# The low parts of the stacked queries, keys and relative terms on Pool instead of VectorE

## The chip, the cores and the metric

The kernel runs on one core of a Trainium2 chip, and the metric is the device time of one execution in microseconds (us). The program drives five instruction queues: TensorE (PE, with its weight loads shown as PEld), VectorE (DVE), ScalarE (ACT), GpSimd (POOL) and SyncE (SP, which issues the loads and stores and a few moves between tiles). Each queue is strictly in order: an instruction that waits for a semaphore holds up everything behind it on its engine.

## The reference, cut to what matters

Two transformer blocks run one after the other on 8 images of 16 x 16 tokens with 192 channels. Both have windowed attention (windows of 14 x 14, 12 heads of 16 channels) and a hidden layer of 768. Block 0 uses a rotary embedding, block 1 relative positions.

```
x -> layer norm -> windows (14 x 14, padded) -> q, k, v = xn @ w_qkv + b
block 0: q, k = rotate(q, k)                    scores = (q * 0.25) . k
block 1: scores = (q * 0.25) . k + q . Rh[row difference] + q . Rw[column difference]
out = softmax(scores) @ v;  x = x + proj(out);  x = x + fc2(gelu(fc1(layer norm(x))))
```

The kernel holds queries, keys and relative terms as two numbers of the matmul's reduced type (fp32r): a high part, which is the value rounded to that type, and a low part, which is the value minus its high part. One matmul over both parts then gives the product nearly in full precision.

## The kernel before, in words

Everything lies in SBUF; one image's 256 tokens are two tiles of 128 rows. Work is placed on a grid of steps, one step for each head of each image, so that an image is 12 steps and several images overlap. Two tables give the step at which each piece of image i is issued, counted from step 12 i: `USES` (L183) for what goes through the three shared PSUM banks and `WORK` (L193) for the rest. Each engine walks the steps and issues its own share of what is due. Within a step VectorE issues the row maximum of a head (`head_max`, L659), then what empties banks, then its pieces of `WORK`; Pool issues its pieces in the order of its own dictionary `work` (L1055).

The pieces around the change, for image i:

- `stats` (VectorE, L511 and L518), `inv_std` (Pool, L1002 and L1006) and `xn` (L324) normalise the tokens. In block 0 images 0 and 1 have their `xn` on VectorE, images 2 to 7 on Pool; in block 1 all on Pool. TensorE transposes `xn` (use `x`, L1127 and L1128), ScalarE and VectorE split the result into XH and XL (L840, L524, L525), and TensorE projects (L1138).
- VectorE adds the bias (QK, L538). In block 0 the rotation follows: cosine half on VectorE (L549), sine half on Pool (L1016), their sum on VectorE (L557). In block 1 TensorE makes the relative terms (L1184), and VectorE shifts them by four predicated copies (L608) and takes bounds from them (L618 to L627, L635).
- ScalarE writes the high parts for token tile t (`hi0`, `hi1` for queries and, in block 1, relative terms; `hk0`, `hk1` for keys; L840 from L863 to L869).
- The low parts are `stack_low` (L577): `lk0` and `lk1` are one subtraction each for keys (L583, 128 x 192); `lo0` and `lo1` are one for queries (L586, 128 x 192), in block 1 a second one for relative terms (L589, 128 x 336), and in `lo1` of block 1 a third, small one (L596, 128 x 36). Each of the four pieces counts `e.lo` up by one.
- TensorE transposes the stacks (`k0`, `q0` and so on, L1200) and waits there for all four: `pe.wait_ge(e.lo, 4 * i + 4)` (L1189). VectorE's next QK waits for them too (L532).
- `xb` (Pool, L1030) adds a bias to X for the residual that VectorE adds later (L690).

In `WORK`, block 0 has `lk0` at step -22 and `lo0`, `lo1`, `lk1` at -21. The `xn` of image i + 1 stands at -33, which is step -21 of image i, and its transpose `x` at -32, which is -20, where `k0` of image i stands as well, behind it. In block 1 `lo0` is at -22 and the other three at -21, `xn` of image i + 1 at -26, and `xb` of image i - 3 at -17. The first steps of block 1's attention (up to -16 of image 0) are issued in pieces between the images of block 0's hidden layers.

Of the kernel before, what the change touches and what calls it, by code (L numbers as in the profile page):

```python
# [6 lines left out]
ALU = mybir.AluOpType  # L7
ACT = mybir.ActivationFunctionType
AX = mybir.AxisListType.X
F32 = mybir.dt.float32  # L10
# [4 lines left out]
B, H, W, C = 8, 16, 16, 192  # L15
NH, HD = 12, 16
WS = 14
# [35 lines left out]
def build(nc, x, rope_cos, rope_sin, layers, consts, out):  # L53

    ctx = ExitStack()
    with ctx:
# [40 lines left out]
        QK = sb("QK", [128, 2, 2 * C])  # L97
        QKab = sb("QKab", [128, 4, 2 * C])
        QKa, QKb = QKab[:, 0:2, :], QKab[:, 2:4, :]
# [160 lines left out]
        def hi_done(l, i, t, keys):  # L260

            return 4 * i + HI[l].index(f"hk{t}" if keys else f"hi{t}") + 1
# [51 lines left out]
        def heads(ap, n=NH):  # L314
            return ap.rearrange("p (h d) -> p h d", h=n)
# [100 lines left out]
        def _(dve):  # L416
# [157 lines left out]
                v.tensor_tensor(VE[i % NVB][0:NE, :, 0:HD], heads(misc(l, "ve", i)[0:NE, 0:C]),  # L574
                                heads(b_qkv[l][0:NE, 2 * C:]), ALU.add).then_inc(e.ve, 1)

            def stack_low(l, i, t, keys):  # L577

                e = E[l]
                src, qs = (QKa, QS0) if l == 0 else (QK, QS)  # L580
                dve.wait_ge(e.hi, hi_done(l, i, t, keys))
                if keys:
                    last = v.tensor_tensor(KS[:, t, :, 32:48], heads(src[:, t, C:]), KS[:, t, :, 0:16].bitcast(F32),  # L583
                                           ALU.subtract)
                else:
                    last = v.tensor_tensor(qs[:, t, :, 16:32], heads(src[:, t, 0:C]), qs[:, t, :, 0:16].bitcast(F32),  # L586
                                           ALU.subtract)
                    if l == 1:
                        last = v.tensor_tensor(  # L589
                            qs[:, t, :, 96:96 + 2 * WS].rearrange("p h (a j) -> p a h j", a=2),  # L590
                            G[:, 2 * t:2 * t + 2, :, 0:WS],
                            qs[:, t, :, 64:64 + 2 * WS].bitcast(F32).rearrange("p h (a j) -> p a h j", a=2),
                            ALU.subtract)
                    if l == 1 and t == 1:
                        dve.wait_ge(e.qrel, i + 1)
                        last = v.tensor_tensor(qs[:, 1, :, 124:127], Mr, qs[:, 1, :, 92:95].bitcast(F32), ALU.subtract)  # L596
                last.then_inc(e.lo, 1)

            def shift(i, k):


# [99 lines left out]
            def attention(l, steps_):  # L701
# [8 lines left out]
                def image_tokens(i):  # L710
                    if l == 0 and i < DVE_TOKENS:
# [4 lines left out]
                        "sh0": lambda i: shift(i, 0), "sh1": lambda i: shift(i, 1),  # L716
                        "sh2": lambda i: shift(i, 2), "sh3": lambda i: shift(i, 3),
                        "bounds": bounds, "qrel": bound_rows, "sums": padding_sums,
                        "lo0": lambda i: stack_low(l, i, 0, False), "lk0": lambda i: stack_low(l, i, 0, True),
                        "lo1": lambda i: stack_low(l, i, 1, False), "lk1": lambda i: stack_low(l, i, 1, True),  # L720
                        "ew0": lambda i: edge_weights(i, 0), "ew1": lambda i: edge_weights(i, 1)}
                empty = {"x": lambda i: split_low(e, NA, i, misc(l, "x", i)),
                         "qk0": lambda i: queries_keys(l, i, 0), "qk1": lambda i: queries_keys(l, i, 1),
# [273 lines left out]
        def _(pool):  # L997
# [24 lines left out]
            def residual_bias(e, i, bias, done):  # L1022
# [7 lines left out]
                    last = g.tensor_tensor(XB[:, t, :], X[:, 2 * i + t, :], bias[:], ALU.add)  # L1030
                last.then_inc(e.xb, 1)

            def clear(l):

                if l == 0:
                    for b in (KS, KM[0]):
                        g.memset(b[:].bitcast(F32), 0.0)
                    for p in range(2):
                        g.memset(mneg[p][:], 0.0)
                        g.memset(WrT[p][:], 1.0)  # L1040
                        g.memset(PET[p][:], 0.0)
                    for p in range(NVB):
                        g.memset(VE[p][:], 0.0)
                else:
                    pool.wait_ge(E[0].kqT, len(KQ_ENGINE[0]) * B)
                g.memset(QS[:].bitcast(F32), 0.0).then_inc(S.cleared, 1)

            def attention(l, steps_):
                e = E[l]

                def image_tokens(i):
                    if l or i >= DVE_TOKENS:
                        normalised_tokens(pool, g.tensor_scalar, e, NA, i)

                work = {"inv_std": lambda i: inv_std(e, NA, i, l),  # L1055
                        "xn": image_tokens, "sine": sine_half,
                        "xb": lambda i: residual_bias(e, i, b_p[l], e.x1)}
                for step in steps_:
# [489 lines left out]
```

## Time and profile before

| what | value |
|---|---|
| median of 3 runs | 646.7 us (646.5 to 653.1) |
| the profiled execution: its own time | 648.72 us |
| the profiled execution: span of the trace | 646.6 us |
| busy: PE, DVE, ACT, POOL | 83%, 66%, 49%, 28% of the span |
| mean granted TensorE clock | 0.914 of full speed |

The stages by the trace: start and block 0's attention to about 260 us, block 0's hidden layers with block 1's first steps among them to about 345 us, block 1's attention to about 570 us, and block 1's hidden layers to the end. A busy share is an average over these stages. Rows of the timeline merge neighbouring instructions of one line; the bracket behind a row is the idle time before it on its engine and what ended it.

### The profile page before, as it was taken

The page shows a single profiled execution, that of the slowest core. Times are in us where ns is not written, and L with a number is a line of the kernel's source. Part 1 is how long each engine was busy: PE and PEld are TensorE (multiplying, and loading weights), DVE is VectorE, ACT ScalarE, POOL GpSimd, SP SyncE. Part 2 cuts the span into 40 slices and gives each one's busy share as a digit, 9 for nine tenths or more (in the row PEclk, how much of TensorE's full clock was granted, in tenths as well). Part 3 has the DMA queues.
Part 4 walks back from the last instruction along what each step waited for, and adds up shares of the span by engine and source line. Part 5 has one row for each costly group of instructions (what it writes and reads, how often), then busy time and mean ns, then how long its engine had stood idle before and what let it go on. Part 6 is the DMA issues. An engine that isn't in the chain of part 4 may idle for free. (4 is left out here: it accounts for less than half of the span.)

```text
span 646.6 us, 13003 instructions
## 1 busy us (share of the span) xinstructions
PE 534.9 (83%) x4638; PEld 471.0 (73%) x4638; DVE 427.9 (66%) x1067; ACT 317.9 (49%) x696; POOL 179.0 (28%) x233
## 2 busy tenths in 40 slices
PE   2476977997978987879988889889798988769995
PEld 1465966786867866779887777778676767569995
DVE  6897796866968745345564997877878685245530
ACT  0121352625536654443544677675776777533331
POOL 7243342506322003131342134040422000012220
PEclk9978697978979976779998799898999999879999
DMA  7300042000000000000000000000000000000001
GB/s 200 87 21 2 1 118 60 3 2 2 2 1 2 3 2 1 1 1 2 1 2 0 1 3 4 1 3 2 2 3 2 2 2 3 3 2 13 25 26 36
DMA packets 11118, 10.43 MB, mean 16 GB/s; under 512 B 3729, under 2 KB 9521, under 8 KB 11057
## 3 DMA queue, kind: packets, MB, share of 16 engines
q1 hardware_dynamic: 9328, 6.80, 3.9%
q10 hardware_dynamic: 1728, 2.81, 1.6%
q8 instruction: 39, 0.64, 0.4%
q14 instruction: 23, 0.18, 0.1%
HBM read 7.76 MB, written 1.57 MB: 14 GB/s over the span
## 5 line engine op out<-in xcount | busy, mean ns | idle before, releaser
L901 ACT ACTIVATE PTb<-ps 98x392 f32<-98x392 f32 x192 | 92.4, 492 | 76.3 <-PE ps L1269 75.3
L659 DVE TENSOR_REDUCE mneg<-ps 98x2 f32<-98x392 f32 x192 | 106.7, 559 | 30.6 <-PE ps L1216 29.6
L1269 PE MATMUL ps<-QT,KM 128*98 128x196 f32 x384 | 81.7, 299 | 13.3 <-DMA QT<-mT 11.6
L1216 PE MATMUL ps<-KM,QT 128*98 128x196 f32 x384 | 75.7, 280 | 16.0 <-DVE mneg L659 12.3
L1138 PE MATMUL ps<-QT,WF 128*128 128x256 f32 x480 | 70.2, 310 | 6.1 <-DVE QT L525 6.1
L1138 PE MATMUL ps<-WQ,XH 128*128 128x384 f32 (+2 forms) x320 | 66.9, 322 | 7.4 <-DVE XH L525 3.7
L1138 PEld LDWEIGHTS ps<-QT,WF 128*128 128x128 f32 x480 | 67.0, 215 | 8.0 <-DVE QT L525 7.5
L1269 PEld LDWEIGHTS ps<-QT,KM 128*98 128x98 f32 x384 | 54.8, 174 | 20.8 <-DMA QT<-mT 14.9
L1216 PEld LDWEIGHTS ps<-KM,QT 128*98 128x98 f32 x384 | 51.9, 172 | 24.0 <-issue 15.8
L324 POOL TENSOR_SCALAR xn<-X,mva,rstda 128x192 f32<-128x192 f32 (+1 forms) x56 | 59.9, 1081 | 1.1
L1138 PEld LDWEIGHTS ps<-WQ,XH 128*128 128x128 f32 (+2 forms) x320 | 52.0, 192 | 10.6 <-DVE XH L525 4.8
L1016 POOL TENSOR_TENSOR QKab<-QK,sin_t 128x192 f32<-128x192 f32 x32 | 26.5, 856 | 107.5 <-DVE QK L538 107.5
L840 ACT ACTIVATE KM<-ps 64x512 fp32r<-64x512 f32 x64 | 37.8, 591 | 36.1 <-PE ps L1200 35.6
L1288 PE MATMUL ps<-PTb,V 98*17 98x196 f32 x768 | 45.2, 356 | 3.8 <-ACT PTb L901 2.8
L1200 PE MATMUL ps<-ident,QS 128*128 128x128 f32 x288 | 43.9, 282 | 2.3 <-DVE V L565 1.5
L1030 POOL TENSOR_TENSOR XB<-X,b_p 128x192 f32<-128x192 f32 x32 | 22.6, 726 | 81.9 <-DVE X L690 81.9
L840 ACT ACTIVATE QT<-ps 128x512 fp32r<-128x512 f32 x72 | 41.9, 597 | 6.3 <-PE ps L1200 3.2
L1002 POOL TENSOR_SCALAR vepsa<-mva 128x2 f32<-128x2 f32 x16 | 10.7, 667 | 122.2 <-DVE mva L518 122.1
L608 DVE COPY_PREDICATED raw<-shm,raw 128x1008 f32<-128x1008 int32 (+3 forms) x32 | 40.7, 1271 | 2.4 <-ACT raw L840 1.9
L976 ACT ACTIVATE PTb<-ps,b 128x256 f32<-128x256 f32 x48 | 20.2, 471 | 39.7 <-PE ps L1138 39.7
L324 DVE TENSOR_SCALAR xnm<-X,mvm,rstdm 128x192 f32<-128x192 f32 x64 | 26.6, 477 | 17.7 <-POOL rstdm L1006 17.7
L1200 PEld LDWEIGHTS ps<-ident,QS 128*128 128x128 f32 x288 | 32.9, 145 | 6.5 <-issue 5.3
(155 smaller groups left out, 1085.5 us busy)
## 6 DMA issues: line engine op xcount, KB each, us to landing
X<-in_x SPq DMA_DIRECT2D x8, 94.5 KB
out<-OT SPq DMA_DIRECT2D x8, 94.5 KB
W<-in_w ACTq DMA_DIRECT2D x1, 576.0 KB, 5.8
W<-in_w SPq DMA_DIRECT2D x1, 576.0 KB, 6.3
raw<-in_w ACTq DMA_DIRECT2D x1, 384.0 KB, 3.6
raw<-in_w ACTq DMA_DIRECT2D x2, 192.0 KB, 4.9
raw<-in_w SPq DMA_DIRECT2D x1, 384.0 KB, 4.2
raw<-in_w SPq DMA_DIRECT2D x2, 192.0 KB, 5.1
```

Of the source, the lines that this page charges most:

```text
L324: last = tensor_scalar(dst, X[:, 2 * i + t, c0:C], b.mv[:, t, 0:1], b.rstd[:, t:t + 1], ALU.subtract, ALU.mult)
L608: v.copy_predicated(G[:, :, :, 0:w], shm[:, :, k:k + 1].unsqueeze(2).broadcast_to([128, 4, NH, w]), G[:, :, :, s:s + w]).then_inc(e.sh, 1)
L659: v.tensor_reduce(mneg[i % 2][0:CH, 0:2, m], bank[0:CH, 0:2 * NM].rearrange("p (t k) -> p t k", t=2), AX, ALU.max, negate=True).then_inc(e ...
L840: return a.activation(dst, src, ACT.Copy)
L901: a.activation(PT[:, n % (2 * GROUP), :], ps[0:CH, ST_BANK + h % 2, 0:2 * NM], ACT.Exp).then_inc(e.pexp, 1)
L1016: last = g.tensor_tensor(heads(QKb[:, t, :], 2 * NH)[:, :, half * k:half * k + half], heads(QK[:, t, :], 2 * NH)[:, :, half - half * k:HD ...
L1030: last = g.tensor_tensor(XB[:, t, :], X[:, 2 * i + t, :], bias[:], ALU.add)
L1138: last = mm(o, w_ if flip else x_, x_ if flip else w_, start=n == 0, stop=n == 4)
L1200: last = T(misc(l, u, i)[:, NT * m + 128 * t:NT * m + 128 * t + 128], src.bitcast(F32), ident[:])
L1216: last = mm(ps[0:CH, S_BANK + h % 2, NM * t:NM * t + NM], q[:, CH * t:CH * t + CH], KM[p][:, h, 0:NM], start=True, stop=True)
L1269: last = mm(o, KM[p][:, h, CH * c:CH * c + CH], q[:, 0:NM], start=True, stop=True)
L1288: last = mm(block_o[32 * j:32 * j + HD + 1, 0:NM], V01[i % NVB][:, c, GROUP * k + j, :], PT[:, (n + j) % (2 * GROUP), NM * c:NM * c + NM], ...
```

## The change

`stack_low` moves as it is from VectorE's program to Pool's: its four or five subtractions are issued as `g.tensor_tensor` in place of `v.tensor_tensor`, with the same tiles, the same semaphores and the same steps. In Pool's dictionary the four pieces stand ahead of `inv_std`, `xn`, `sine` and `xb`, so within a step they are issued first.

```diff
 (VectorE's program)
-            def stack_low(l, i, t, keys):
-
-                e = E[l]
-                src, qs = (QKa, QS0) if l == 0 else (QK, QS)
-                dve.wait_ge(e.hi, hi_done(l, i, t, keys))
...
-                        "lo0": lambda i: stack_low(l, i, 0, False), "lk0": lambda i: stack_low(l, i, 0, True),
-                        "lo1": lambda i: stack_low(l, i, 1, False), "lk1": lambda i: stack_low(l, i, 1, True),
 (Pool's program)
+            def stack_low(l, i, t, keys):
+
+                e = E[l]
+                src, qs = (QKa, QS0) if l == 0 else (QK, QS)
+                pool.wait_ge(e.hi, hi_done(l, i, t, keys))
+                if keys:
+                    last = g.tensor_tensor(KS[:, t, :, 32:48], heads(src[:, t, C:]), KS[:, t, :, 0:16].bitcast(F32),
+                                           ALU.subtract)
+                else:
+                    last = g.tensor_tensor(qs[:, t, :, 16:32], heads(src[:, t, 0:C]), qs[:, t, :, 0:16].bitcast(F32),
+                                           ALU.subtract)
+                    if l == 1:
+                        last = g.tensor_tensor(
+                            qs[:, t, :, 96:96 + 2 * WS].rearrange("p h (a j) -> p a h j", a=2),
+                            G[:, 2 * t:2 * t + 2, :, 0:WS],
+                            qs[:, t, :, 64:64 + 2 * WS].bitcast(F32).rearrange("p h (a j) -> p a h j", a=2),
+                            ALU.subtract)
+                    if l == 1 and t == 1:
+                        pool.wait_ge(e.qrel, i + 1)
+                        last = g.tensor_tensor(qs[:, 1, :, 124:127], Mr, qs[:, 1, :, 92:95].bitcast(F32), ALU.subtract)
+                last.then_inc(e.lo, 1)
...
-                work = {"inv_std": lambda i: inv_std(e, NA, i, l),
+                work = {"lo0": lambda i: stack_low(l, i, 0, False), "lk0": lambda i: stack_low(l, i, 0, True),
+                        "lo1": lambda i: stack_low(l, i, 1, False), "lk1": lambda i: stack_low(l, i, 1, True),
+                        "inv_std": lambda i: inv_std(e, NA, i, l),
                         "xn": image_tokens, "sine": sine_half,
```

Pool's queue in block 0, one image's turn, before (`a0_` are block 0's semaphores; `vepsa` and `rstda` are `inv_std`):

```order
L1016 TENSOR_TENSOR QKab<-QK,sin_t 128x24x8 [waits a0_qkr,a0_qk]
L1016 TENSOR_TENSOR QKab<-QK,sin_t 128x24x8 x3
L1002 TENSOR_SCALAR vepsa<-mva 128x2 [waits a0_aggr]
L1006 TENSOR_TENSOR rstda<-vepsa,nhalf 128x2 [waits a0_xn,a0_veps]
L1030 TENSOR_TENSOR XB<-X,b_p 128x192 [waits a0_x1]
L1030 TENSOR_TENSOR XB<-X,b_p 128x192
L324 TENSOR_SCALAR xn<-X,mva,rstda 128x192 [waits a0_xT,a0_rstd]
L324 TENSOR_SCALAR xn<-X,mva,rstda 128x64
L324 TENSOR_SCALAR xn<-X,mva,rstda 128x192
L324 TENSOR_SCALAR xn<-X,mva,rstda 128x64
```

The same turn with the change:

```order
L992 TENSOR_TENSOR QKab<-QK,sin_t 128x24x8 [waits a0_qkr,a0_qk]
L992 TENSOR_TENSOR QKab<-QK,sin_t 128x24x8 x3
L978 TENSOR_SCALAR vepsa<-mva 128x2 [waits a0_aggr]
L982 TENSOR_TENSOR rstda<-vepsa,nhalf 128x2 [waits a0_xn,a0_veps]
L1006 TENSOR_TENSOR XB<-X,b_p 128x192 [waits a0_x1]
L1006 TENSOR_TENSOR XB<-X,b_p 128x192
L1015 TENSOR_TENSOR KS<-QKab,KS 128x12x16 [waits a0_hi]
L1018 TENSOR_TENSOR QS<-QKab,QS 128x12x16 [waits a0_hi] x2
L1015 TENSOR_TENSOR KS<-QKab,KS 128x12x16 [waits a0_hi]
L324 TENSOR_SCALAR xn<-X,mva,rstda 128x192 [waits a0_xT,a0_rstd]
L324 TENSOR_SCALAR xn<-X,mva,rstda 128x64
L324 TENSOR_SCALAR xn<-X,mva,rstda 128x192
```

The four low parts of image i, which wait for ScalarE's high parts, stand between `inv_std`/`xb` and the four instructions of `xn` of image i + 1.

VectorE's queue in block 1, one image's turn, before:

```order
L525 TENSOR_TENSOR XH<-ps,XH 64x256
L586 TENSOR_TENSOR QS<-QK,QS 128x12x16 [waits a1_hi]
L589 TENSOR_TENSOR QS<-raw,QS 128x2x12x14
L699 TENSOR_TENSOR PET<-PET,WrT 32x360 [waits weights_in1,a1_pet]
L659 TENSOR_REDUCE mneg<-ps 98x2 [waits a1_smm]
L679 RECIPROCAL rden<-ps 128x12 [waits a1_oTmm]
L683 TENSOR_TENSOR ON<-ps,rden 128x192 [waits a1_onTmm,a1_rden]
L679 RECIPROCAL rden<-ps 128x12 [waits a1_oTmm]
L683 TENSOR_TENSOR ON<-ps,rden 128x192 [waits a1_onTmm,a1_rden]
L583 TENSOR_TENSOR KS<-QK,KS 128x12x16 [waits a1_hi]
...
L659 TENSOR_REDUCE mneg<-ps 98x2 [waits a1_smm]
L538 TENSOR_TENSOR QK<-ps,b_qkv 128x384 [waits a1_hi,a1_qfT,a1_lo,a1_qkmm]
```

The same turn with the change:

```order
L525 TENSOR_TENSOR XH<-ps,XH 64x256
L677 TENSOR_TENSOR PET<-PET,WrT 32x360 [waits weights_in1,a1_pet]
L637 TENSOR_REDUCE mneg<-ps 98x2 [waits a1_smm]
L657 RECIPROCAL rden<-ps 128x12 [waits a1_oTmm]
L661 TENSOR_TENSOR ON<-ps,rden 128x192 [waits a1_onTmm,a1_rden]
L657 RECIPROCAL rden<-ps 128x12 [waits a1_oTmm]
L661 TENSOR_TENSOR ON<-ps,rden 128x192 [waits a1_onTmm,a1_rden]
L637 TENSOR_REDUCE mneg<-ps 98x2 [waits a1_smm]
L538 TENSOR_TENSOR QK<-ps,b_qkv 128x384 [waits a1_hi,a1_qfT,a1_lo,a1_qkmm]
```

Two instructions ahead of the normalised outputs ON and five behind them are gone from this queue, and the wait of QK for `a1_lo` is now one for Pool.

## Rows read from the trace of the kernel before

**Rows 1.** Page, part 1: busy us (share of the span) and instructions of each engine.
```profile
PE 534.9 (83%) x4638; PEld 471.0 (73%) x4638; DVE 427.9 (66%) x1067; ACT 317.9 (49%) x696; POOL 179.0 (28%) x233
```
**Rows 2.** Waits: engine, tile, line, releaser: us in total, times, longest us.
```profile
PE ps L1127 <- POOL xn L324: 15.1, 4, 4.6
```
**Rows 3.** Timeline of POOL, block 0: start us, us, engine, line, op, tiles, count, idle before.
```profile
151.76 1.15 POOL L1030 TENSOR_TENSOR XB<-X,b_p 128x192 f32<-128x192 f32 x2
152.90 3.99 POOL L324 TENSOR_SCALAR xn<-X,mva,rstda 128x192 f32<-128x192 f32 x4
```
**Rows 4.** Timeline of PE, DVE and ACT beside it.
```profile
157.03 0.45 PE L1127 MATMUL ps<-ident,xn 128*128 128x128 f32 x1 [3.49 <-POOL xn L324]
...
153.20 0.41 DVE L583 TENSOR_TENSOR KS<-QKab,KS 128x192 fp32r<-128x192 f32 x1
...
152.21 0.93 ACT L840 ACTIVATE QS<-QKab 128x384 fp32r<-128x384 f32 x2
```
**Rows 5.** Source lines L583 and L589 on DVE: duration ns min/median/max, starts, forms.
```profile
L583 DVE TENSOR_TENSOR KS<-QK,KS x16: 348/350/359, 336.3 to 524.1; 128x192 fp32r<-128x192 f32 x16
...
L589 DVE TENSOR_TENSOR QS<-raw,QS x16: 493/501/894, 334.7 to 523.6; 128x336 fp32r<-128x336 f32 x16
```
**Rows 6.** Source line L1016 on POOL, same columns, and its group by line (busy us, mean ns).
```profile
L1016 POOL TENSOR_TENSOR QKab<-QK,sin_t x32: 575/590/1777, 25.4 to 198.6; 128x192 f32<-128x192 f32 x32
...
L1016 POOL TENSOR_TENSOR QKab<-QK,sin_t 128x192 f32<-128x192 f32 x32 | 26.5, 856 | 107.5 <-DVE QK L538 107.5
```
**Rows 7.** Timeline of POOL, other turns of block 0 (those at 96.56 and 177.99 repeat 152.90).
```profile
46.29 4.72 POOL L324 TENSOR_SCALAR xn<-X,mva,rstda 128x192 f32<-128x192 f32 x4
67.70 3.95 POOL L324 TENSOR_SCALAR xn<-X,mva,rstda 128x192 f32<-128x192 f32 x4
123.12 3.12 POOL L324 TENSOR_SCALAR xn<-X,mva,rstda 128x192 f32<-128x192 f32 x4
```
**Rows 8.** Timeline of PE at two of these turns; ScalarE's high parts at the first.
```profile
74.62 0.41 PE L1127 MATMUL ps<-ident,xn 128*128 128x128 f32 x1
126.39 0.30 PE L1127 MATMUL ps<-ident,xn 128*128 128x128 f32 x1
...
L840 ACT ACTIVATE QS<-QKab x2: 512/513/514, 69.2 to 69.6; 128x384 fp32r<-128x384 f32 x2
```
**Rows 9.** Windows: us, busy (x) of PE, PEld, DVE, ACT, POOL, PEclk, DMA share, GB/s.
```profile
158.00:160.00 2.00, 2.00 (x19) 1.47 (x21) 0.85 (x2) 1.57 (x3) 0.00 (x0) 0.50 0.04 8
```
**Rows 10.** Timeline of DVE, block 1, one image's turn.
```profile
462.69 0.33 DVE L627 TENSOR_TENSOR raw<-raw 128x12 f32<-128x12 f32 x3
465.12 0.36 DVE L586 TENSOR_TENSOR QS<-QK,QS 128x192 fp32r<-128x192 f32 x1
465.92 0.52 DVE L699 TENSOR_TENSOR PET<-PET,WrT 32x360 f32<-32x360 f32 x1
469.08 0.35 DVE L583 TENSOR_TENSOR KS<-QK,KS 128x192 fp32r<-128x192 f32 x1
```
**Rows 11.** Timeline of ACT in the same turn.
```profile
462.00 0.48 ACT L840 ACTIVATE QS<-raw 128x336 fp32r<-128x336 f32 x1
465.06 0.49 ACT L840 ACTIVATE QS<-raw 128x336 fp32r<-128x336 f32 x1
466.36 0.52 ACT L840 ACTIVATE KS<-QK 128x384 fp32r<-128x384 f32 x1
```
**Rows 12.** Timeline of PE in the same turn, and at the last image's.
```profile
467.72 0.42 PE L1138 MATMUL ps<-WQ,XH 128*128 128x384 f32 x1 [0.72 <-DVE ON L683]
470.52 0.63 PE L1200 MATMUL ps<-ident,KS 128*128 128x128 f32 x4
524.50 0.66 PE L1200 MATMUL ps<-ident,KS 128*128 128x128 f32 x4 [1.18 <-DVE KS L583]
```
**Rows 13.** Timeline, DVE and POOL side by side while both read SBUF.
```profile
336.46 1.31 POOL L1030 TENSOR_TENSOR XB<-X,b 128x192 f32<-128x192 f32 x2 [5.76 <-DVE X L764]
...
337.24 0.89 DVE L589 TENSOR_TENSOR QS<-raw,QS 128x336 fp32r<-128x336 f32 x1
```

More of the change, by code:

```diff
@@ L575, in edge_values @@
                                 heads(b_qkv[l][0:NE, 2 * C:]), ALU.add).then_inc(e.ve, 1)
-            def stack_low(l, i, t, keys):
-                e = E[l]
-                src, qs = (QKa, QS0) if l == 0 else (QK, QS)
-                dve.wait_ge(e.hi, hi_done(l, i, t, keys))
[L582 to L597, printed above, removed]
             def shift(i, k):
```

## The prediction

> **What bounds the kernel now.** I read the page first, then the waits, then the timeline of one image's turn in each block, and the timeline of Pool for all turns. The page makes the change look harmless: Pool is busy 28% of the span and VectorE 66% [rows 1]. The reader should distrust that share. In the waits TensorE sits idle 15.1 us, in four places, for `xn` from Pool [rows 2], so Pool, nearly idle on average, ends a wait of the bounding engine once per image in block 0.
>
> The turn at 152.90 shows how [rows 3, 4]. Pool finishes `xb`, starts `xn` of the next image at 152.90 and ends it 3.99 us later, at 156.89. TensorE has been idle for 3.49 us by then, and starts `x` at 157.03. VectorE does its four low parts in just that gap, from 153.20 on. They are on nobody's path there: `k0`, which waits for them, stands behind `x` in TensorE's queue. What the change takes off VectorE in block 0 is therefore free already, and what it puts on Pool is put ahead of `xn`.
>
> In block 1 it is the other way round. Pool's `xn` is long done, and the chain runs through VectorE: XH, the low part `lo0` (465.12 to 465.92), L699, a row maximum, ON, then TensorE's projection at 467.72, which had waited for ON [rows 10, 12]. The other three pieces end at 469.43, before `k0` at 470.52.
>
> **Price of a low part.** On VectorE 0.35 us for 128 x 192 and 0.50 for 128 x 336 [rows 5]. No subtraction of two tiles into fp32r runs on Pool in this trace; the nearest row is the sine half, a product of two SBUF tiles, also 128 x 192 and in short pieces: 0.59 median, 0.575 at best, 0.856 in the mean, where VectorE works in the same tiles [rows 6]. I take 0.59 and keep 0.575 and 0.856 as ends. For 128 x 336 I scale, 0.59 x 336 / 192 = 1.03, with 0.59 and 1.5 (0.856 scaled) as ends. The Trainium skill's GPSIMD Engine Reference (section 4.1, engine selection) speaks against the change: it wants elementwise work with two inputs on VectorE, being about 2 times slower on GpSimd. The rows give 0.59 / 0.35 = 1.7; by the page's 2 a low part would cost 0.70 and the sum below would grow by 4 x 0.11 x 6 = 2.6 us.
>
> **Block 0: what lies on the path.** Four low parts ahead of `xn` are 4 x 0.59 = 2.36 us. `xn` itself gets shorter: 3.12 us where VectorE has no low parts beside its start (123.12), 3.99 where it has [rows 3, 7], and the change takes those away. ScalarE's high parts are done by 153.14 [rows 4], so only the second or third low part could wait for them, and at 0.59 each none does.
> - Turns at 96.56, 152.90 and 177.99 (images 4, 6, 7): 2.36 + 3.12 - 3.99 = +1.49 each, **+4.5**.
> - Turn at 46.29 (image 2), `xn` 4.72 before [rows 7]: 2.36 + 3.12 - 4.72 = **+0.8**.
> - Turn at 67.70 (image 3): Pool now stops behind `lk0` until the high parts of 69.2 and 69.6, 0.51 each, are there [rows 8], so the last low part ends near 71.5 and `xn` at 74.6. `x` started at 74.62, held by TensorE's own work [rows 8]. Between 0 and 1: **+0.5**.
> - Turn at 123.12 (image 5): `xn` ended at 126.24 and `x` followed at 126.39 with TensorE at work until then [rows 7, 8]. There is no slack and no low part in `xn`'s way to take out: **+2.4**.
>
> Images 0 and 1 have `xn` on VectorE, so their turns cost nothing. Together **+8.2**. Nothing behind takes it back: after `x` come ScalarE's XH, VectorE's XL and the next projection, each waiting for the one before. By 0.856 for a low part it would be 4 x 0.27 x 6 = 6.4 more. After such a gap TensorE's granted clock is 0.50, the level of 1.2 GHz, for a while [rows 9]; a gap of 5 us may make that stretch longer, which I leave in the range.
>
> **Block 1: what VectorE gains.** The low parts of one tile's queries leave the chain: 465.92 - 465.12 = 0.80 us per image [rows 10]. The five instructions behind ON lie beside TensorE's projection and give nothing. Pool must be in time for `k0`, in the old clock at 470.52 - 0.80 = 469.72. ScalarE's high parts end at 462.48, 465.55 and 466.88 [rows 11]. Pool: `lo0` 462.5 to 464.1, `lk0` to 464.7, `lo1` from 465.6 with 0.59 + 1.03 + 0.25 (the small one, between 0.11 by its size and 0.59) to 467.5, `lk1` to 468.1. That is 1.6 us early; with both upper ends (`lo1` until 468.3, `lk1` until 469.1) still 0.6. VectorE's QK waits for Pool as well, but would come there at 467.7, behind a row maximum, and needs the projection anyway. `xb` of an older image goes behind the low parts, and its residual is due four steps later.
>
> Against the 0.80 stands contention. Where Pool adds two SBUF tiles (two adds, 1.31 us) VectorE's L589 takes 0.89 instead of 0.50 [rows 5, 13], so 0.39 is lost by an instruction that meets one of Pool's. `lo0` now starts at 462.5, beside L627 (462.69) [rows 10], which is on the chain. I charge one such meeting a bit above that row, 0.5, for Pool's instruction is longer here: 0.80 - 0.50 = 0.3 gained per image, images 1 to 6: **-1.8**. At the last image `k0` waited 1.18 for `lk1` [rows 12], and Pool has no ON and no row maximum ahead of it: **-1.0**. At the first image Pool's residual bias for the hidden layer stands behind `lo0`, and `k0` waits for `lk1` itself (0.59 - 0.35 = 0.24): **+0.5**. Together **-2.3**.
>
> **Sum.** +8.2 - 2.3 = +5.9. Against the profiled execution 648.72 + 5.9 = 654.6; that execution is 2.0 above the median of 646.7, so the median goes to **652.6**, 0.9% slower. What this kernel's measurement can tell from no change is about 1%, or 640.2 to 653.2.
>
> **Rivals.**
> - **VectorE's relief wins** (faster). If block 1 is bound by VectorE as a whole, all that leaves it counts: 4 x 0.35 + 2 x 0.50 = 2.4 us per image [rows 5], over seven images 17 us, against 8.2 lost: 638. For it: the chain does run through VectorE ahead of the projection [rows 10, 12]. Against it: `k0` follows TensorE's own work without a noted wait [rows 12], so what leaves VectorE behind ON frees nobody. It decides from 1.2 us gained per image. Chance 0.10.
> - **The two engines block each other** (slower by more). A low part of Pool and an instruction of VectorE with two SBUF inputs meet two or three times per image in block 1 (the bounds, L635, L699), 0.39 to 1.0 each on VectorE's chain, and Pool's run at 0.856. Block 1 then loses 0.5 per image instead of gaining 0.3 (+5.6 on the sum), block 0 half of the 6.4 more: 652.6 + 5.6 + 3.2 = 661. For it: 0.89 against 0.50 [rows 13], and 0.856 against 0.59 [rows 6]. Against it: most of VectorE's work beside the low parts reads PSUM. This is what the Trainium skill's SBUF — State Buffer (section "SBUF: two separate sides") would have: the pair of ports is locked for a whole instruction, and the other engine blocks fully. The 0.39 agrees in kind. Chance 0.30.
> - **Nothing shows**. The start of `xn` is late but other waits in block 0 give it back, as at 67.70: 645 to 649. Chance 0.10; the 3.49 us gap, and no gap at all at 123.12, speak against it.
> - **The forecast**, 649 to 656: chance 0.50.
>
> **Range and chances.** 645 to 663: from just above the relief case to just above the blocking case, which leaves out most of the first and the tail of the second. Faster by over 1%: 0.07, most of the first rival. Within: 0.46, from the case without effect, the lower part of the forecast's own range and a little of the first rival. Slower: 0.47, from the blocking case and the upper part of the forecast's.
>
> **What would show it.** In block 0 TensorE's wait for `xn` grows from 15.1 us to near 23, in five places, with low parts directly ahead of `xn` on Pool and `xn` near 3.1. VectorE's busy time falls by 32 us (64 x 0.35, 16 x 0.5 and 8 small ones), Pool's rises by some 52 (64 x 0.59, 16 x 1.03, 2 for the small ones, less 5 in `xn`). In block 1 the distance between two `k0` shortens by a few tenths. I am wrong if Pool's low part is far from 0.59, if the distance between two `x` in block 0 does not grow by about 1.5, or if block 1's turn moves by over 1 us either way.

## The result, and the profile after

The change makes the kernel **1.2% slower**: 655.9 us median of 20 runs against 647.1 of the kernel before (20 runs), ratio 1.0117 [1.0086, 1.0148]. The ratios here compare executions in the faster of the kernel's two states alone, so they can differ a little from the ratio of the medians (1.0135 here). The profiled execution took 656.28 us (span 654.5) against 648.72, a difference of 7.6 where the prediction had 5.9.

The page of the kernel after, part 1 (against [rows 1]), then TensorE's waits (against [rows 2]). Its lines have moved: VectorE's by 22 to 24, so L637 is the old L659 and L605 the old L627; the low parts are now L1015 to L1028.

```profile
PE 532.2 (81%) x4638; PEld 468.4 (72%) x4638; DVE 408.6 (62%) x979; ACT 317.7 (49%) x696; POOL 220.5 (34%) x321
```

```profile
PE ps L1127 <- POOL xn L324: 22.1, 6, 5.2
PE ps L1216 <- DVE mneg L637: 14.3, 13, 3.2
PE ps L1127 <- DVE xn L324: 7.2, 1, 7.2
```

The wait for Pool's `xn` went from 15.1 us in four places to 22.1 in six. Two more waits have grown, and the prediction names neither: that for a row maximum (12.3 before), and that for VectorE's own `xn` of image 1 (5.3 before).

Three turns of block 0, Pool's timeline (against [rows 3, 7]), and `x` on TensorE for the same turns:

```profile
46.99 0.60 POOL L1015 TENSOR_TENSOR KS<-QKab,KS 128x192 fp32r<-128x192 f32 x1
47.67 1.14 POOL L1018 TENSOR_TENSOR QS<-QKab,QS 128x192 fp32r<-128x192 f32 x2
48.77 0.58 POOL L1015 TENSOR_TENSOR KS<-QKab,KS 128x192 fp32r<-128x192 f32 x1
49.34 3.12 POOL L324 TENSOR_SCALAR xn<-X,mva,rstda 128x192 f32<-128x192 f32 x4
...
126.86 3.22 POOL L324 TENSOR_SCALAR xn<-X,mva,rstda 128x192 f32<-128x192 f32 x4
...
157.57 0.60 POOL L1015 TENSOR_TENSOR KS<-QKab,KS 128x192 fp32r<-128x192 f32 x1 [1.17 <-ACT KS L816]
159.76 1.15 POOL L1018 TENSOR_TENSOR QS<-QKab,QS 128x192 fp32r<-128x192 f32 x2 [1.59 <-ACT QS L816]
```

```profile
52.61 0.45 PE L1127 MATMUL ps<-ident,xn 128*128 128x128 f32 x1 [5.16 <-POOL xn L324]
130.22 0.30 PE L1127 MATMUL ps<-ident,xn 128*128 128x128 f32 x1 [2.21 <-POOL xn L324]
164.70 0.45 PE L1127 MATMUL ps<-ident,xn 128*128 128x128 f32 x1 [4.35 <-POOL xn L324]
```

The low parts stand ahead of `xn`, `xn` is back at 3.12 us (4.72 at that turn before), and TensorE stops for 2.21 us ahead of 130.22, where it had no gap at all before. The table gives how much later than in the kernel before `x` of each image starts, from the starts of the same matmul in both traces, beside what the prediction summed up to that turn, and the same for four kernels of the experiments.

| `x` of image | 1 | 2 | 3 | 4 | 5 | 6 | 7 |
|---|---|---|---|---|---|---|---|
| start before, us | 32.38 | 51.15 | 74.62 | 100.69 | 126.39 | 157.03 | 182.28 |
| predicted | 0 | +0.8 | +1.3 | +2.8 | +5.2 | +6.7 | +8.2 |
| after | +0.9 | +1.5 | +0.6 | +2.0 | +3.8 | +7.7 | +9.0 |
| block 0 untouched (e1) | 0.0 | 0.0 | -1.4 | -1.9 | -1.9 | -2.8 | -2.0 |
| `xn` first on Pool (e3) | +0.9 | -0.7 | -2.7 | -3.0 | -2.9 | -3.5 | -5.9 |
| `xn` first, bounds first (e6) | +0.9 | -0.7 | -1.7 | -2.5 | -3.3 | -4.5 | -5.3 |
| VectorE behind `xn` (e10) | 0.0 | -1.1 | -2.6 | -3.4 | -3.4 | -5.2 | -5.5 |

In block 0, e1 is the kernel before, and still its starts differ by up to 2.8 us. So a single start in this table is known to 2 or 3 us, and only larger or repeated differences mean something.

The price of a low part on Pool by source line, and VectorE's L605 (L627 before); the columns are those of [rows 5]:

```profile
L1015 POOL TENSOR_TENSOR KS<-QKab,KS x16: 585/597/697, 30.0 to 213.8; 128x192 fp32r<-128x192 f32 x16
L1021 POOL TENSOR_TENSOR QS<-raw,QS x16: 852/860/885, 339.9 to 528.3; 128x336 fp32r<-128x336 f32 x16
L1028 POOL TENSOR_TENSOR QS<-raw,QS x8: 247/256/271, 343.8 to 529.1; 128x36 fp32r<-128x36 f32 x8
L605 DVE TENSOR_TENSOR raw<-raw x24: 162/170/847, 339.4 to 525.2; 128x12 f32<-128x12 f32 x24
```

L605 is not part of the change, and its longest instruction went from 0.170 to 0.847 us. Where that happens, on all engines, in one turn of block 1 (against [rows 10]):

```profile
469.87 0.48 ACT L816 ACTIVATE QS<-raw 128x336 fp32r<-128x336 f32 x1
470.36 0.73 DVE L605 TENSOR_TENSOR raw<-raw 128x12 f32<-128x12 f32 x3
470.44 0.62 POOL L1018 TENSOR_TENSOR QS<-QK,QS 128x192 fp32r<-128x192 f32 x1 [4.17 <-ACT QS L816]
471.01 0.55 DVE L637 TENSOR_REDUCE mneg<-ps 98x2 f32<-98x392 f32 x1
471.71 0.39 PE L1216 MATMUL ps<-KM,QT 128*98 128x196 f32 x2 [1.43 <-DVE mneg L637]
```

Pool's first low part (0.62 us) starts inside VectorE's three small additions (the last step of the bounds), and these take 0.73 instead of 0.33. The row maximum behind them on VectorE is late by as much, and TensorE waits for it; the same wait in the kernel before, from its timeline:

```profile
463.64 0.39 PE L1216 MATMUL ps<-KM,QT 128*98 128x196 f32 x2 [1.23 <-DVE mneg L659]
```

It was 1.23 us there and is 1.43 now. In the turn of image 1 both subtractions of Pool's `lo0` (the second from 367.43, 0.88 us) hold up one addition each, and the three take 1.41 for 0.33:

```profile
366.80 0.67 POOL L1018 TENSOR_TENSOR QS<-QK,QS 128x192 fp32r<-128x192 f32 x1 [1.80 <-ACT QS L816]
366.93 1.41 DVE L605 TENSOR_TENSOR raw<-raw 128x12 f32<-128x12 f32 x3
368.96 0.39 PE L1216 MATMUL ps<-KM,QT 128*98 128x196 f32 x2 [3.19 <-DVE mneg L637]
```

TensorE waits 3.19 us there, against 2.12 at the same place before, and at the last image 1.68 against 1.26.

**One thing before the experiments.** The time of this kernel goes with the mean granted clock of TensorE of each execution. Over the 75 executions of the kernel before whose clock is on record, a straight line through time and clock falls 4.7 us for each 0.01 of clock; over the changed kernel's 20 it falls 4.8. So each kernel is given a second number, read off its own line at clock 0.915: what it would take if it had been granted the same clock as the others. It is worked out and not measured, and the lines are rough where the runs are 6 or lie far from 0.915: the slopes run from 2.3 (e7) to 4.9 (e3). With the slope of 4.7 for all, e6 would be at -7.6, e7 at -7.5 and e10 at -3.1; the others but e4 stay within 0.2. The number has a second limit. The clock is partly an effect of the edit (e5 and e6 below), so equal clock shows an edit's direct cost and not all of it. The ratios are the measurement.

| kernel | median us | ratio to before | mean clock | at 0.915, less the 650.0 of the kernel before |
|---|---|---|---|---|
| before | 647.34 | | 0.921 | 0 |
| the change | 655.88 | 1.0117 [1.0086, 1.0148] | 0.915 | +5.3 |
| e1, block 1 only | 650.02 | 1.0053 [1.0015, 1.0092] | 0.910 | -2.7 |
| e2, block 0 only | 655.99 | 1.0165 [1.0102, 1.0228] | 0.919 | +7.6 |
| e3, `xn` first | 645.89 | 0.9987 [0.9948, 1.0026] | 0.913 | -5.5 |
| e4, block 0 twice | 680.53 | 1.0530 [1.0479, 1.0582] | 0.893 | not read, too far off |
| e5, block 1, bounds first | 645.32 | 0.9983 [0.9950, 1.0017] | 0.917 | -3.6 |
| e6, `xn` and bounds first | 639.08 | 0.9899 [0.9856, 0.9942] | 0.922 | -8.7 |
| e7, e6 and image 0 on VectorE | 639.70 | 0.9900 [0.9869, 0.9930] | 0.921 | -9.0 |
| e8, block 1 without `lo0` | 646.46 | 0.9994 [0.9955, 1.0033] | 0.921 | -0.6 |
| e9, the change, bounds first | 650.96 | 1.0062 [1.0027, 1.0097] | 0.919 | +2.4 |
| e10, VectorE behind `xn` | 642.97 | 0.9940 [0.9913, 0.9968] | 0.925 | -4.1 |

The kernels e1 to e4 ran on one chip, e5 to e8 on one, e9 and e10 on one, each beside the kernel before.

### The profile page after: what moved, and what is told of

It reads as the page before. It is cut to its first block, busy times and chain, and to the rows that moved or that the text cites. A ratio compares the mean times of both kernels' runs of the same rounds, so it can differ in the third digit from the quotient of the medians.

```text
span 654.5 us, 13003 instructions
## 1 busy us (share of the span) xinstructions
PE 532.2 (81%) x4638; PEld 468.4 (72%) x4638; DVE 408.6 (62%) x979; ACT 317.7 (49%) x696; POOL 220.5 (34%) x321
## 4 chain that ended last, share of the span: by engine, by line
PE 43%; DVE 17%; issue 14%; POOL 13%; ACT 7%; DMA 5%; ACTq 1%; SPq 0%; POOLq 0%; DVEq 0%
PE ps L1138 9%; PE ps L1394 6%; PE ps L1288 6%; DMA QT<-mT 4%; POOL xn L324 4%; PE ps L1321 4%; PE ps L1269 3%; DVE raw L586 3%; PE ps L1216 3%; PE ps L1200 3%; PE ps L1184 2%; DVE mneg L637 2%; POOL QKab L992 2%; POOL XB L1006 2%; ACT QT L816 1%
## 5 line engine op out<-in xcount | busy, mean ns | idle before, releaser
L637 DVE TENSOR_REDUCE mneg<-ps 98x2 f32<-98x392 f32 x192 | 106.2, 559 | 36.2 <-PE ps L1216 35.1
L1138 PE MATMUL ps<-WQ,XH 128*128 128x384 f32 (+2 forms) x320 | 64.7, 315 | 6.1 <-DVE XH L525 3.6
L1138 PEld LDWEIGHTS ps<-WQ,XH 128*128 128x128 f32 (+2 forms) x320 | 49.7, 184 | 9.2 <-DVE XH L525 4.8
L324 POOL TENSOR_SCALAR xn<-X,mva,rstda 128x192 f32<-128x192 f32 (+1 forms) x56 | 54.8, 990 | 0.8
L978 POOL TENSOR_SCALAR vepsm<-mvm 128x2 f32<-128x2 f32 x16 | 3.1, 191 | 122.2 <-DVE mvm L518 122.2
```

The lines of the kernel that those rows point to most:

```text
L324: last = tensor_scalar(dst, X[:, 2 * i + t, c0:C], b.mv[:, t, 0:1], b.rstd[:, t:t + 1], ALU.subtract, ALU.mult)
L637: v.tensor_reduce(mneg[i % 2][0:CH, 0:2, m], bank[0:CH, 0:2 * NM].rearrange("p (t k) -> p t k", t=2), AX, ALU.max, negate=True).then_inc(e ...
L1138: last = mm(o, w_ if flip else x_, x_ if flip else w_, start=n == 0, stop=n == 4)
```

## The experiments

**Theory 1**: block 0 loses because four low parts stand ahead of `xn` in Pool's queue; block 1 gains a little on VectorE's chain. **Theory 2**: the two engines block each other. **Theory 3**: what leaves VectorE counts wherever it is.

### e1 and e2: each block alone

```diff
+        def on_pool(l, i, t, keys):
+            return l == 1          # e1; in e2: l == 0
 (VectorE's stack_low)
+                if on_pool(l, i, t, keys):
+                    return
 (Pool's stack_low)
+                if not on_pool(l, i, t, keys):
+                    return
```

Expected of e1:

> Low parts on Pool in block 1 only; block 0 keeps them on VectorE, in its old place. Theory 1 (place in the queue: the loss is the later start of xn in block 0, and block 1 gives a little back): faster than the kernel before by 0.7 us in each of some six turns of block 1, about -4 us, ratio 0.994, and xn in block 0 as in the kernel before (3.99 us, TensorE waits about 15 us for it). Theory 2 (Pool is the worse engine for this work wherever it is done, and its SBUF reads block VectorE): block 1 loses, +1 us or more, ratio 1.002 or above.

Expected of e2:

> Low parts on Pool in block 0 only; block 1 keeps them on VectorE. Theory 1: the whole loss and somewhat more than the full change, +9 to +12 us, ratio 1.014 to 1.018, with the step of TensorE against the kernel before reached by the end of block 0 and none after it. Theory 2: part of the loss, +4 us, ratio 1.006, the rest being block 1's.

e2 met theory 1 at 1.0165. e1 missed it: block 1 alone is slower, 1.0053, where theory 1 expected 0.994. By the number e1 is what theory 2 expected (1.002 or above), while e2 is far above theory 2's 1.006: so block 0 is as theory 1 has it, and in block 1 the engines do block each other. At equal clock the two are +7.6 and -2.7, in sum +4.9, and the change has +5.3: read so, the direct costs add up and lie near the forecast's terms of +8.2 and -2.3. What e1 has besides is a lower clock, 0.910. In TensorE's windows of e1 (us, busy, granted clock, DMA share, GB/s) the turns whose bounds lie near 461 and 517 show it:

```profile
460.00:465.00 5.00, 2.75 (x23) 0.85 0.01 2
465.00:470.00 5.00, 5.00 (x52) 0.81 0.00 0
515.00:520.00 5.00, 3.31 (x26) 0.81 0.01 3
520.00:525.00 5.00, 5.00 (x63) 0.85 0.01 3
```

The kernel before has 1.00 throughout from 450 to 550, but it has two such falls in the turns ahead, at 409 and 436. Each of the two falls comes behind a gap of TensorE at the row maximum that follows the bounds, here at the first of them; VectorE's and Pool's rows ahead of it show the meeting:

```profile
461.12 0.73 DVE L631 TENSOR_TENSOR raw<-raw 128x12 f32<-128x12 f32 x3
461.20 0.62 POOL L1047 TENSOR_TENSOR QS<-QK,QS 128x192 fp32r<-128x192 f32 x1 [4.18 <-ACT QS L844]
461.77 0.55 DVE L663 TENSOR_REDUCE mneg<-ps 98x2 f32<-98x392 f32 x1
462.48 0.39 PE L1245 MATMUL ps<-KM,QT 128*98 128x196 f32 x2 [1.43 <-DVE mneg L663]
```

From this came the refined theory that e5 and e6 test: the meeting costs 0.4 us of VectorE directly (in image 1's turn 1.1), and again through the clock.

### e3: `xn` ahead of the low parts on Pool

```diff
 (Pool's dictionary: the four low parts behind xn, sine and xb)
-                work = {"lo0": ..., "lk0": ..., "lo1": ..., "lk1": ...,
-                        "inv_std": lambda i: inv_std(e, NA, i, l),
+                lows = {"lo0": ..., "lk0": ..., "lo1": ..., "lk1": ...}
+                work = {"inv_std": lambda i: inv_std(e, NA, i, l),
...
-                        "xb": lambda i: residual_bias(e, i, b_p[l], e.x1)}
+                        "xb": lambda i: residual_bias(e, i, b_p[l], e.x1), **lows}
 (WORK[0])
-             "hk0": -23, "hk1": -23, "lk0": -22, "lk1": -21},
+             "hk0": -23, "hk1": -23, "lk0": -21, "lk1": -21},
```

> All low parts on Pool as in the change, but in block 0 lk0 goes one step later and all four stand behind xn in Pool's queue. Theory 1: the delay is gone and xn even gets shorter, for neither Pool's nor VectorE's low parts stand beside it: 3.1 instead of 3.99 us, x 0.9 us earlier in four or five turns, k0 covered by TensorE's other work from image 3 on. With block 1's gain: -5 to -8 us against the kernel before, ratio 0.988 to 0.993. Theory 2: the work on Pool is the same, so the loss stays near +8 us, ratio 1.01. A third outcome, about the time before, would say that k0 now waits for what x no longer waits for.

The whole loss is gone, with the same number of low parts on Pool: 0.9987 against 1.0117. The edit has two parts, the new order and `lk0` one step later, without which `lk0` would still be issued ahead of `xn`. The gain beyond that was smaller than expected (0.988 to 0.993), and the clock, 0.913, points at where the rest is: block 1 is still as in e1, and e6 tests this. Pool's timeline and `x` at the turn of [rows 3], where `xn` took 3.99:

```profile
150.22 3.13 POOL L324 TENSOR_SCALAR xn<-X,mva,rstda 128x192 f32<-128x192 f32 x4
153.31 0.60 POOL L1018 TENSOR_TENSOR QS<-QKab,QS 128x192 fp32r<-128x192 f32 x1
153.50 0.30 PE L1127 MATMUL ps<-ident,xn 128*128 128x128 f32 x1
155.64 0.66 PE L1200 MATMUL ps<-ident,KS 128*128 128x128 f32 x4
```

### e4: block 0's low parts issued twice

Each low part of block 0 is computed a second time into the same place, the first one counting up a semaphore `twice` of its own.

```diff
+                if l == 0:
+                    stack_low_once(l, i, t, keys, twice, 4 * i + LOWS.index((t, keys)) + 1)
+                stack_low_once(l, i, t, keys, E[l].lo, None)
```

> The change, with each low part of block 0 computed twice in a row on Pool (the second waits for the first), so that the suspected cost is doubled. Theory 1: four more instructions of 0.6 us and a hop of about 0.1 us each ahead of xn, 2.7 us per turn, in the turns of images 2 to 7 and in part that of image 1: +16 to +19 us on the change's time, ratio to the kernel before 1.035 to 1.042. If the delay of xn were covered in part, it would be clearly less, +8 or below.

The direction is theory 1's, the size is above it: 1.053 against 1.035 to 1.042. Pool's queue and TensorE's `x` at the turn of image 4 show the dose where it was expected:

```profile
103.56 1.27 POOL L1023 TENSOR_TENSOR KS<-QKab,KS 128x192 fp32r<-128x192 f32 x2
104.80 2.47 POOL L1026 TENSOR_TENSOR QS<-QKab,QS 128x192 fp32r<-128x192 f32 x4
107.22 1.25 POOL L1023 TENSOR_TENSOR KS<-QKab,KS 128x192 fp32r<-128x192 f32 x2
...
111.73 0.45 PE L1137 MATMUL ps<-ident,xn 128*128 128x128 f32 x1 [7.46 <-POOL xn L324]
```

The gap is 7.46 us where the change has 4.82 at this turn, 2.6 more. Six turns make 16 us of the 24.6 that e4 is slower than the change. The mean clock fell from 0.915 to 0.893, which by 4.7 us for 0.01 is another 10: 26 against the 24.6 measured. This split is an estimate, from a slope taken at higher clocks. In the two traces `x` of image 7 starts 14.7 us later in e4 than in the change.

### e5 and e6: block 1's `lo0` behind VectorE's bounds

```diff
 (Pool's stack_low)
+                if l == 1 and t == 0 and not keys:
+                    pool.wait_ge(e.qrel, i + 1)
                 pool.wait_ge(e.hi, hi_done(l, i, t, keys))
```

`e.qrel` is counted up by L635, the last of VectorE's bounds. e5 is e1 with this wait, e6 is e3 with it. Expected of e5:

> Low parts on Pool in block 1 alone, with Pool's lo0 held until VectorE's bounds (the row maxima at L622, L627 and the split at L635) are done, so that the two engines do not meet there. Theory 1 (meeting): the meeting stretches VectorE's L627 from 0.33 to 0.73 us and TensorE's gap behind the bounds from 1.2 to 1.4 and more; that gap lowers the granted clock for a while, and this is what turned block 1's direct gain of 2.6 us (read at equal mean clock) into 3 us slower. Then here L627 is 0.33 again, the mean clock returns from 0.910 to about 0.918, and the time is 642 to 645 us, ratio 0.992 to 0.997. Rival (the clock falls for another reason, for example the shorter turn itself): L627 is 0.33 and the clock stays near 0.910, the time 649 to 651, ratio 1.003 to 1.007.

Expected of e6:

> The change with two further edits: block 0's low parts behind xn in Pool's queue, and block 1's lo0 behind VectorE's bounds. Theory 1 (meeting in block 1 costs clock): both gains add, 5.4 us at equal clock with the clock back near 0.919, so 639 to 642 us, ratio 0.987 to 0.992. Rival (clock falls for another reason): no change against the kernel with xn first alone, 645 to 647, ratio 0.997 to 1.000.

e5 moved from e1's 1.0053 to 0.9983, e6 from e3's 0.9987 to **0.9899**, and the mean clock rose in both, from 0.910 to 0.917 and from 0.913 to 0.922. e6 lies within theory 1's expectation; e5 just above it at 0.9983, against 0.992 to 0.997, and in the median at 645.3 against 642 to 645. A wait put in makes the kernel faster by 5 to 7 us between the medians, or 0.7% and 0.9% by the two ratios. The same turn in e5, and its clock over the turn:

```profile
461.62 0.33 DVE L631 TENSOR_TENSOR raw<-raw 128x12 f32<-128x12 f32 x3
461.87 0.56 DVE L663 TENSOR_REDUCE mneg<-ps 98x2 f32<-98x392 f32 x1
462.57 0.39 PE L1247 MATMUL ps<-KM,QT 128*98 128x196 f32 x2 [1.03 <-DVE mneg L663]
462.61 0.17 DVE L639 CAST QS<-raw 128x36 fp32r<-128x36 f32 x1
462.86 0.60 POOL L1049 TENSOR_TENSOR QS<-QK,QS 128x192 fp32r<-128x192 f32 x1 [5.34 <-DVE QS L639]
```

```profile
455.00:470.00 15.00, 12.57 (x142) 1.00 0.02 4
```

Pool starts 0.25 us after the start of L639, L631 is back at 0.33 and the gap at 1.03. In windows of 5 us from 450 to 545 e5 shows 1.00, where e1 had its two falls. These windows show the place and not the mean: the profiled execution of e5 has a clock of 0.911 over its span, e1's 0.913. The direct delay can be read from e3 and e6, whose gaps behind the bounds are 3.20 against 2.12 at image 1, 1.41 to 1.43 against 1.02 in four turns and 1.66 against 1.26 at the last image: 3.1 us in all. The medians fell by 4.7 and 6.8, so by this estimate 2 to 4 us are clock.

### e7: image 0's low parts of block 0 back on VectorE

```diff
+        def on_pool(l, i, t, keys):
+            return l == 1 or i > 0
```

> As the kernel before this one in the list, but image 0's four low parts of block 0 are done by VectorE, as in the kernel before. In the change x of image 1 starts 0.86 us later, which the theory of meetings puts down to VectorE's own xn of image 1 (1.56 us against 1.10) running beside Pool's low parts. Theory of meetings: those rows are back at 1.10 and x of image 1 starts within 0.2 of the kernel before, the total 0.5 to 1 us less than the kernel with Pool alone. Rival (image 1 is late for another reason, a wait): x of image 1 stays 0.6 to 0.9 late and nothing is gained.

The mechanism is as expected, the time is not to be told apart. VectorE's timeline at image 1's `xn`, first of the change, then of e7:

```profile
30.11 0.57 DVE L501 COPY VE<-vcon 64x12 f32<-64x12 f32 x1
31.52 1.56 DVE L324 TENSOR_SCALAR xn<-X,mva,rstda 128x192 f32<-128x192 f32 x4
```

```profile
29.99 0.16 DVE L504 COPY VE<-vcon 64x12 f32<-64x12 f32 x1
30.99 1.10 DVE L327 TENSOR_SCALAR xn<-X,mva,rstda 128x192 f32<-128x192 f32 x4
```

`x` of image 1 starts at 32.24 in e7, against 33.29 in e6, 33.23 after and 32.38 before. But the median is 639.70 against 639.08 of e6: less than a microsecond this early, if it reaches the end at all, is not to be seen there.

### e8: block 1 without `lo0`

```diff
+        def on_pool(l, i, t, keys):
+            return l == 1 and (keys or t == 1)
```

> Block 0 all on VectorE; in block 1 lk0, lo1 and lk1 on Pool and lo0, the one on the chain of waits, on VectorE. If the gain of block 1 is lo0's alone and the clock's fall comes from lo0 meeting the bounds: no gain at equal clock (turn within 0.2 us of before), mean clock as before (0.918 to 0.922), 646 to 648 us, ratio 0.998 to 1.002. If what leaves VectorE counts wherever it is: 3 x 0.4 us per image, 7 images, 639 us, ratio 0.987. If the later low parts meet VectorE on the chain (the row maximum, L699): 0.3 to 0.5 us per image lost, 649 to 651, ratio 1.003 to 1.006.

The first case holds: 0.9994 at clock 0.921. Three of block 1's four pieces can be on either engine; the gain at equal clock (-3.6 in e5) is that of `lo0`. By the ratios alone neither e5 nor e8 can be told from the kernel before. This also rules theory 3 out, which expected 639. The later pieces do meet VectorE, in a place of their own:

```profile
463.25 0.85 DVE L703 TENSOR_TENSOR PET<-PET,WrT 32x360 f32<-32x360 f32 x1
463.68 1.15 POOL L1050 TENSOR_TENSOR QS<-raw,QS 128x336 fp32r<-128x336 f32 x1
```

TensorE then waits 1.06 us for ON in this turn (0.72 before), and 1.02 at the row maximum (1.23 before). In the change itself this meeting does not happen: L677, as the line is called there, never takes more than 0.525.

### e9: the change with block 1's wait alone

The edit is that of e5, in the change.

> The change with one edit: block 1's lo0 on Pool waits for VectorE's bounds. Block 0 stays as the change has it. Theory (block 0's queueing ahead of xn costs about 8 us, block 1 without the meeting gains about 4 and no clock): 647 + 8 - 4, so 650 to 653 us, ratio 1.005 to 1.009, mean clock about 0.918, and TensorE's wait for xn still above 20 us. Rival (the meeting in block 1 matters only where block 0 is in order): 654 to 657, ratio 1.011 to 1.015, clock near 0.915.

650.96 us, clock 0.919, TensorE's wait for `xn` 21.9 us: the theory's case. The meeting in block 1 costs the change about 5 us although block 0 is as the change has it. Three pairs (e1 and e5, e3 and e6, the change and e9) give 4.7, 6.8 and 4.9 between the medians, and 0.7, 0.9 and 0.5% by the ratios. The members of a pair ran at different times, each beside the kernel before.

### e10: no low part on Pool, but VectorE's behind `xn`

```diff
 (WORK[0] of the kernel before)
-             "hk0": -23, "hk1": -23, "lk0": -22, "lk1": -21},
+             "hk0": -23, "hk1": -23, "lk0": -21, "lk1": -21},
 (VectorE's stack_low)
+                if l == 0 and 1 <= i < B - 1 and t == 0 and not keys:
+                    dve.wait_ge(e.xn, i + 2)
```

> The kernel before, with all low parts on VectorE, but block 0's four of an image held until Pool's xn of the next image is done (images 1 to 6). It asks where block 0's gain of the kernel with xn first came from. Theory (meeting: xn takes 3.99 us beside VectorE's low parts and 3.12 without): xn 3.1, x of images 2 to 7 each some 0.8 us earlier, 4 to 5 us in all, 642 to 644 us, ratio 0.992 to 0.995. Rival (it came from the load taken off VectorE): here VectorE's 1.4 us lands behind xn, in front of XL, which x needs next; nothing gained or up to 0.5 us lost per image, 647 to 650, ratio 1.000 to 1.005.

0.9940 [0.9913, 0.9968]: all work on the engine it had before, one wait more and `lk0` one step later, and the kernel is faster. Pool, VectorE and TensorE at the turn of [rows 3, 4]:

```profile
148.53 3.12 POOL L324 TENSOR_SCALAR xn<-X,mva,rstda 128x192 f32<-128x192 f32 x4
151.68 0.36 DVE L588 TENSOR_TENSOR QS<-QKab,QS 128x192 fp32r<-128x192 f32 x1 [2.29 <-POOL xn L324]
151.79 0.45 PE L1129 MATMUL ps<-ident,xn 128*128 128x128 f32 x1 [2.59 <-POOL xn L324]
```

TensorE's gap is 2.59 instead of 3.49: the 0.87 by which `xn` got shorter. The six `xn` of block 0 on Pool take 23.9 us in the kernel before and 19.4 in e3 and in e10, 4.5 less in both. The last rows of the table of `x` show 5 to 6 us gained up to image 7 in e3, e6 and e10, of which, by e1's row, some 2 may be scatter. So block 0's gain over the kernel before does not need the low parts on Pool; it comes with keeping them from running beside Pool's `xn`.

## Why the prediction held, point by point

The forecast of 652.6 us, range 645 to 663, slower as the likeliest side, holds the measured 655.9. Its mechanism in block 0 is the one that acts. In block 1 both of its effects are there, but not their balance: it forecast a gain, and e1 alone is slower. It summed +5.9, and at equal clock the change has +5.3; the rest of the median goes with the clock, 0.915 against 0.921, near 3 us by the slope, a term that it did not have.

- **A low part on Pool, 0.59 us** [rows 6]: measured 0.58 to 0.60 in the median. Here the Trainium skill's GPSIMD Engine Reference (section 4.1, engine selection) would have 2 times VectorE's time; 0.597 / 0.350 is 1.7, as the sine half already was.
- **128 x 336, 1.03 us, scaled from 128 x 192**: too high, it measured 0.86. Between 128 x 36 (0.256) and 128 x 192 (0.597) the price rises 2.2 ns per column, between 128 x 192 and 128 x 336 by 1.8, so there is a fixed part of near 0.2 and scaling by the width overstates. It changed nothing, for Pool is in time for `k0` in the steady turns.
- **Block 0, +8.2**: +9.0 at image 7's `x`, and e2 has +7.6 at equal clock, +8.6 between the medians. The single turns are less exact. Image 1 was taken as free and cost 0.9: VectorE's own `xn`, with one SBUF input tile, runs beside Pool's low parts of image 0, which e7 shows. Image 2 cost 0.6 instead of 0.8, image 3 -0.9 instead of +0.5. Image 6 cost 3.8 instead of 1.5: here the low parts do wait for ScalarE's high parts, 1.17 and 1.59 us, which the prediction excluded from [rows 4] of the old timing. The rotation (L557) that they need starts at 155.01 instead of 150.00. In e2, with the same block 0, no low part waits in this turn and image 6 costs 1.3. The traces differ ahead of it: TensorE waits 2.42 us for the DMA `QT<-mT` in the change (0.96 in e2), and its clock over 155.0 to 157.5 is 0.50 (1.00 in e2). Why that DMA came later is open. Image 5 had 1.9 for 2.4, images 4 and 7 1.4 and 1.3 for 1.5; at image 7 `xn` had taken 4.14 before and not the 3.99 that [rows 7] give it, which makes the forecast 1.3 as measured. That the sum came out well is thus partly luck: two terms too small, two too large, where the single turns of e1, with block 0 untouched, scatter by up to 1.4 us.
- **Nothing behind takes it back**: mostly so. By 269 us 6.1 of the 9.0 are left, at the end of the span 7.8. The longer stretches of low clock that were left in the range did not show here: over 40 to 260 us the granted clock is 0.88 after and 0.86 before.
- **Block 1, -2.3**: right as a direct cost (e1 at equal clock -2.7), wrong as a contribution to the time (e1 slower by 2.7 us between the medians). The meeting of `lo0` with L627 was charged at 0.5 and measured 0.40 in the steady turns and 1.08 at image 1, where both subtractions of `lo0` meet it. **The step that was mis-sized is what this charge costs in the end**: the delay lies on the path to a row maximum for which TensorE waits anyway. With the meeting the gaps are longer by 3.1 us in all and the mean clock over the runs is lower in each of three pairs of kernels (0.910 and 0.917, 0.913 and 0.922, 0.915 and 0.919), and together this was worth 4.7 to 6.8 us. That the part above 3.1 comes through the clock is an inference from these means and the slope.
- **The last image, -1.0**: the wait of 1.18 for the keys' low part is gone, as forecast, but little of it was gained. The gap behind the bounds grew from 1.26 to 1.68, and the clock fell to 1.2 GHz right at its end. From the matmul behind that gap to the one at 529.52 in the kernel before are 9.98 us, and 9.59 in the change: of the 1.18, 0.39 is left, and the longer gap of 0.42 takes it.
- **VectorE busy 32 us less, Pool 52 more**: measured 19.3 and 41.5. The page counts overlapping instructions once, and consecutive low parts start 0.27 us apart on VectorE and 0.55 on Pool, so a busy share falls or rises by less than count times duration. By the groups of lines VectorE's low parts were 32.2 us, and L605 took 4.2 of it back.

**The rivals.** VectorE's relief wins (638): excluded by 1.0117, and its mechanism by e8. The engines block each other (661): true in kind in four places (L605, image 1's `xn`, L703 in e8, and `xn` beside VectorE's low parts before the change). Two are new in the change and on its path: L605, and image 1's `xn`, which costs 0.9 us there and nothing that e7 could measure at the end. For block 1 alone this rival had the sign right (e1 slower by 2.7 us between the medians, where it has 3.5) and the forecast had not; its `xn` and low parts at a raised price in block 0 did not come (0.597). As the Trainium skill's SBUF — State Buffer (section "SBUF: two separate sides") has it, the later instruction waits for the whole of the other; the trace agrees: nine additions of L605 take 0.57 to 0.85 for 0.17, each starts 0.06 to 0.14 us behind the start of a subtraction of Pool, and each ends 0.03 to 0.04 behind that subtraction's end. Nothing shows: excluded by 1.0117.

**Still open**: which executions meet a fall of the clock at a given gap. Eleven profiles, each of one execution, show two things. At the last image the gap of 1.66 to 1.68 of the kernels with the meeting (the change, e1, e3) was met by a fall to 1.2 GHz at its end in all three, and the gap of 1.26 of the eight others (e4 left out) in none. In the four turns ahead of it nothing can be told apart: a fall came within 2.5 us of the gap's end in 5 of 12 turns with gaps of 1.41 to 2.44, and in 11 of 32 with gaps of 1.01 to 1.35, two of them in the kernel before and one in e5. Beyond the last image only the means over the runs (0.910 against 0.917) support the clock's part.

## What to carry to other kernels

An engine that is idle on average may still be the last to arrive once per iteration: before moving work to it, look at what stands behind the new work in its queue, and put the awaited instruction first. Moving an elementwise operation between VectorE and Pool matters less than when it runs against the other engine's SBUF reads; a wait that keeps the two apart made this kernel 0.6% faster with no work moved (e10) and, with the move, made it 1.0% faster than the kernel before (e6), by the two ratios 2.2% faster than the change (0.9899 / 1.0117). And where TensorE waits in every turn, a delay on that path can cost more than its length (here 3.1 us of longer gaps and 4.7 to 6.8 us of time). Put the mean granted clock of each kernel beside its time: a difference can be the clock's scatter, and it can be the edit's own effect on the clock, as in e5 and e6.

## What the runs showed of the hardware beyond the expected

- Instructions of VectorE with a single SBUF input tile are held up by Pool's two-input subtraction as well: `xn` (TENSOR_SCALAR, four instructions) 1.56 us for 1.10, and a COPY of 64 x 12 took 0.57 for 0.16.
- It works both ways. Pool's 128 x 336 took 1.15 beside L703, and 0.86 otherwise; `xn` on Pool took 3.99 beside VectorE's low parts and 3.12 without them.
- The granted clock moves this kernel's time by 4.7 us per 0.01, 0.7%, over executions of the same program with clocks from 0.911 to 0.935. This is as large as most of the edits here.
